# Two value products a block in place of three, and masks as 64-row products, in a transformer kernel on one core

## The edit

The high and low parts of the values now stand beside each other (17 columns: high, ones, low), so that the high exponentials meet both in one product of 17 columns; the low exponentials meet the high part in a second product of 9. The PSUM bank holds 28 blocks of 17 columns and 4 of 9; those 4 keep three products. DVE reads a block's two halves, scales each and adds them. A mask is written by two products of 64 rows by 64 columns of the array in place of one of 128 by 128: plain scores use array rows 0 to 63, turned scores rows 64 to 127. The fill products write the bank of the coming plain scores, after the wait for that bank, where they wrote unused columns of the value bank before that wait; in A1 one heat product a step is added, and the two fills more at round 2 become one more at rounds 6 and 7. Not shown: at the ends of the attention layers, the statistics, turned rows and scatters of the following layer are started at other rounds, semaphore counts follow, and `first_rows` is split in two.

```diff
+WIDE = 2 * HD + 1
+NWIDE = 28
...
-        masksb = sb("masksb", [P, 4, P], BF16)
+        masksb = sb("masksb", [P, 8, P], BF16)
...
-        vaug = [sb("vaug", [P, 2, 4, H, HD + 1], F16)[:],
-                flat[:, 10 * P:10 * P + 4 * H * (HD + 1)].bitcast(F16)
-                .rearrange("p (l t h x) -> p l t h x", l=2, t=4, h=H)]
+        vaug = [sb("vaug", [P, 4, H, WIDE], F16)[:],
+                flat[:, 10 * P:10 * P + 2 * H * WIDE].bitcast(F16).rearrange("p (t h x) -> p t h x", t=4, h=H)]
...
-                act.activation(masksb[:], masks, ACT.Copy).then_inc(s_consta, 1)
+                act.activation(masksb[:, 0:4, :], masks, ACT.Copy).then_inc(s_consta, 1)
+                for out_, in_ in ((slice(0, WIN), slice(WIN, P)), (slice(WIN, P), slice(0, WIN))):
+                    act.activation(masksb[out_, 4:8, :], masks[in_], ACT.Copy).then_inc(s_consta, 1)
...
-                            pv = PS[:, 7, 0:2 * H * (HD + 1)].rearrange("p (t h x) -> p t h x", t=2, h=H)
+                            wide = PS[:, 7, 0:NWIDE * WIDE].rearrange("p (b x) -> p b x", x=WIDE)
+                            narrow = PS[:, 7, NWIDE * WIDE:].rearrange("p (b x) -> p b x", x=HD + 1)
+                            attb = att[:].rearrange("p t (h x) -> p (t h) x", h=H)
+                            recb = rec[:].rearrange("p t h -> p (t h)")
                             dve.wait_ge(s["pv"], (i + 1) * NPV[kind])
-                            dve.reciprocal(rec[:], pv[:, :, :, HD]).then_inc(s["rec"], 1)
-                            dve.wait_ge(s["rec"], i + 1)
-                            dve.tensor_tensor(att[:].rearrange("p t (h x) -> p t h x", h=H), pv[:, :, :, 0:HD],
-                                              rec[:].unsqueeze(3).broadcast_to([P, 2, H, HD]), ALU.mult)\
+                            dve.reciprocal(recb[:, 0:NWIDE], wide[:, :, HD]).then_inc(s["rec"], 1)
+                            dve.reciprocal(recb[:, NWIDE:], narrow[:, :, HD]).then_inc(s["rec"], 1)
+                            dve.wait_ge(s["rec"], i * 4 + 2)
+                            wrec = recb[:, 0:NWIDE].unsqueeze(2).broadcast_to([P, NWIDE, HD])
+                            dve.tensor_tensor(att_l[:].rearrange("p (b x) -> p b x", x=HD), wide[:, :, HD + 1:WIDE], wrec,
+                                              ALU.mult).then_inc(s["rec"], 1)
+                            dve.tensor_tensor(attb[:, 0:NWIDE, :], wide[:, :, 0:HD], wrec, ALU.mult)\
+                               .then_inc(s["rec"], 1)
+                            dve.tensor_tensor(attb[:, NWIDE:, :], narrow[:, :, 0:HD],
+                                              recb[:, NWIDE:].unsqueeze(2).broadcast_to([P, 2 * H - NWIDE, HD]), ALU.mult)\
                                .then_inc(s["at"], 1)
+                            dve.wait_ge(s["rec"], (i + 1) * 4)
+                            attw = att[:].rearrange("p t c -> p (t c)")[:, 0:NWIDE * HD]
+                            dve.tensor_tensor(attw, attw, att_l[:], ALU.add).then_inc(s["at"], 1)
...
-                                dve.tensor_tensor(vaug[par][:, 1, 0:NV, :, 0:HD],
+                                dve.tensor_tensor(vaug[par][:, 0:NV, :, HD + 1:WIDE],
                                                   PS[:, 5, 0:NV * P].rearrange("p (t h x) -> p t h x", t=NV, h=H),
-                                                  vaug[par][:, 0, 0:NV, :, 0:HD], ALU.subtract).then_inc(s["vl"], 1)
+                                                  vaug[par][:, 0:NV, :, 0:HD], ALU.subtract).then_inc(s["vl"], 1)
...
                     def masked(bank, which):
 
-                        pe.matmul(PS[:, bank, :].rearrange("p (g k) -> p g k", g=G), identb[:],
-                                  masksb[:, which, :].unsqueeze(1).broadcast_to([P, G, P]),
-                                  start=True, stop=False, skip_group_check=True)
-
-                    def fill(count):
+                        src = bank // 2
+                        rows = slice(src * WIN, (src + 1) * WIN)
+                        for dst in range(2):
+                            out_ = slice(dst * WIN, (dst + 1) * WIN)
+                            pe.matmul(PS[out_, bank, :].rearrange("p (g k) -> p g k", g=G), identb[rows, rows],
+                                      masksb[rows, which + 4 * (src != dst), :].unsqueeze(1).broadcast_to([WIN, G, P]),
+                                      start=True, stop=False, skip_group_check=True)
+
+                    def fill(count, bank):
 
                         for _ in range(count):
-                            pe.matmul(PS[:, 7, 2 * H * (HD + 1):], identb[:],
-                                      masksb[:].rearrange("p a c -> p (a c)")[:, 0:512 - 2 * H * (HD + 1)],
+                            pe.matmul(PS[:, bank, 0:512 - 2 * H * (HD + 1)], identb[:],
+                                      masksb[:, 0:4, :].rearrange("p a c -> p (a c)")[:, 0:512 - 2 * H * (HD + 1)],
                                       start=True, stop=True)
...
+                    def scores_open(i, par, r, unread):
 
                         qt, kb, c = rounds[r]
                         if r == 0:
                             pe.wait_ge(s["qk16"], i * 4 + 4)
                         if positive(i * NR + (r - 1)):
                             pe.wait_ge(s["mx"], i * NR + (r - 1))
+                        fill(unread, r % 2)
                         if not causal or qt == kb:
                             masked(r % 2, 0 if causal else 2)
...
                         for g in range(G):
-                            at = (qt * H + 4 * g + c) * (HD + 1)
-                            o = PS[:, 7, at:at + HD + 1]
+                            b = qt * H + 4 * g + c
+                            at = b * WIDE if b < NWIDE else NWIDE * WIDE + (b - NWIDE) * (HD + 1)
                             for kb in range(qt + 1 if causal else 1):
                                 at_r = (NR * par + rounds.index((qt, kb, c))) % 8
-
-                                for n_, (hp, hv) in enumerate(((0, 0), (1, 0), (0, 1))):
-                                    pr = prob16[hp][:, at_r, g, :]
-                                    if causal:
-                                        ins = pe.matmul(o, pr, vaug[par][:, hv, kb, 4 * g + c, :],
-                                                        start=kb == 0 and n_ == 0, stop=kb == qt and n_ == 2)
+                                high, low = (prob16[part][:, at_r, g, :] for part in range(2))
+                                for w in range(1 if causal else 2):
+                                    row = slice(0, P) if causal else slice(w * WIN, (w + 1) * WIN)
+                                    v = vaug[par][:, kb if causal else 2 * qt + w, 4 * g + c, :]
+                                    o = PS[row, 7, at:at + (WIDE if b < NWIDE else HD + 1)]
+                                    if b < NWIDE:
+                                        pe.matmul(o, high[:, row], v, start=kb == 0, stop=False, skip_group_check=True)
                                     else:
-                                        for w in range(2):
-                                            ins = pe.matmul(o[w * WIN:(w + 1) * WIN, :], pr[:, w * WIN:(w + 1) * WIN],
-                                                            vaug[par][:, hv, 2 * qt + w, 4 * g + c, :],
-                                                            start=n_ == 0, stop=n_ == 2, skip_group_check=True)
+                                        pe.matmul(o[:, 0:HD + 1], high[:, row], v[:, 0:HD + 1], start=kb == 0,
+                                                  stop=False, skip_group_check=True)
+                                        pe.matmul(o[:, 0:HD], high[:, row], v[:, HD + 1:WIDE], start=False,
+                                                  stop=False, skip_group_check=True)
+                                    ins = pe.matmul(o[:, 0:HD + 1], low[:, row], v[:, 0:HD + 1], start=False,
+                                                    stop=kb == qt or not causal, skip_group_check=True)
                         ins.then_inc(s["pv"], 1)
...
                         for r in range(NR):
+                            unread = 0
                             if now and not nxt:
                                 if r < 2:
                                     heat(EARLY, 6)
                                 else:
-                                    fill(ALONE[kind])
+                                    fill(ALONE[kind], 5 if causal else 0)
                             elif now and r >= 2:
                                 if not nn and r >= NR // 2:
-                                    fill(LATE[kind])
+                                    unread = LATE[kind]
                                 elif not (causal and nn and r in place["products"]):
-                                    fill(FILL[kind] + (2 if r == 2 and not causal else 0))
```

(90 more changed lines are left out.)

## The computation

```python
x = x + 0.5 * L0_ffn(layernorm(x))      # F0
x = x + L0_attn(layernorm(x))           # A0: causal softmax(q k / sqrt(8) + alibi) v
x = x + 0.5 * L0_ffn(layernorm(x))      # F0
x = x + 0.5 * L1_ffn(layernorm(x))      # F1
x = x + L1_attn(layernorm(x))           # A1: each chunk of 64 queries, a band of 64 keys
x = x + 0.5 * L1_ffn(layernorm(x))      # F1
```

## Where the time went without the edit

| | before |
|---|---|
| time, median of 3 runs (lowest to highest) | 827.57 us (825.3 to 827.98) |
| the profiled execution: its own time / its span | 819.66 us / 817.9 us |
| busy of the span: PE / PEld / DVE / ACT / POOL | 750.1 / 575.1 / 520.6 / 396.3 / 404.9 us |
| chain that ended last: PE / DVE / issue / ACT / POOL | 70% / 11% / 8% / 4% / 3% |
| A0, 170 to 190 us: PE / DVE / ACT / POOL busy | 19.74 / 14.75 / 14.72 / 13.78 us, granted clock 1.00 |

### One profiled run, no edit

The page is one execution under the profiler, slowest core; times in us unless marked ns, Lnnn a source line. Parts: engine busy times, 40 slices in busy tenths (PEclk is TensorE's granted clock), DMA queues, the critical chain, the costliest instruction groups (busy, mean ns, idle before and its releaser), DMA issues.

```text
span 817.9 us, 22744 instructions
## 1 busy us (share of the span) xinstructions
PE 750.1 (92%) x8800; PEld 575.1 (70%) x8800; DVE 520.6 (64%) x1496; ACT 396.3 (48%) x738; POOL 404.9 (50%) x379
## 2 busy tenths in 40 slices
PE   4998988999999997989997999589999999998994
PEld 3887865676777666878873788357777777647884
DVE  6878875777777674788883455376666675633441
ACT  3455422877777763435420454146666644404441
POOL 3522341667666665643654133215555556842554
PEclk9999998999999997999999999899999998999998
DMA  8311880000000001300002111100000000022331
GB/s 275 106 42 32 309 261 1 2 2 2 2 2 2 2 3 46 110 27 27 14 14 83 35 49 48 68 1 4 4 3 2 4 2 3 22 84 37 43 42 10
DMA packets 20235, 37.36 MB, mean 46 GB/s; under 512 B 5033, under 2 KB 15026, under 8 KB 19618
## 3 DMA queue, kind: packets, MB, share of 16 engines
q1 hardware_dynamic: 14464, 29.44, 11.2%
q0 software_dynamic: 5072, 4.68, 2.9%
q10 hardware_dynamic: 594, 1.78, 0.6%
HBM read 30.16 MB, written 14.63 MB: 55 GB/s over the span
## 4 chain that ended last, share of the span: by engine, by line
PE 70%; DVE 11%; issue 8%; ACT 4%; DMA 3%; POOL 3%; SPq 1%; POOLq 0%; DVEq 0%; ACTq 0%
PE PS L1689 6%; PE PS L1487 6%; PE PS L1588 5%; PE PS L1488 4%; PE PS L2005 4%; PE PS L1489 4%; PE PS L1696 4%; PE PS L1779 4%; PE PS L1783 3%; PE PS L1986 3%; PE PS L1718 3%; PE PS L1988 3%; PE PS L1987 3%; PE PS L1483 2%; PE PS L1996 2%
## 5 line engine op out<-in xcount | busy, mean ns | idle before, releaser
L660 POOL TENSOR_TENSOR big<-stage,big 128x512 f16<-128x512 f32 x160 | 183.6, 1163 | 103.4 <-ACT stage L855 102.9
L851 ACT ACTIVATE big<-PS 128x512 f16<-128x512 f32 x160 | 95.7, 598 | 46.0 <-PE PS L1747 33.8
L1283 DVE TENSOR_REDUCE mpad<-PS 128x4 f16<-128x512 f32 x96 | 66.8, 697 | 59.5 <-PE PS L1724 47.5
L855 ACT ACTIVATE stage<-PS 128x512 f32<-128x512 f32 x160 | 96.1, 600 | 6.2 <-POOL big L660 6.0
L1689 PE MATMUL PS<-masksb,identb 128*128 128x512 bf16 x256 | 87.6, 388 | 3.1 <-DVE mpad L1283 1.1
L1588 PE MATMUL PS<-w,big 128*128 128x128 f32 x576 | 80.3, 283 | 9.6 <-DVE big L1173 9.4
L1588 PEld LDWEIGHTS PS<-w,big 128*128 128x128 f32 x576 | 72.2, 193 | 19.5 <-DVE big L1173 15.0
L1139 DVE SCALAR_TENSOR_TENSOR residual<-PS,cw,residual 128x128 f32<-128x128 f32 x288 | 80.5, 342 | 4.5 <-PE PS L1588 4.5
L798 ACT ACTIVATE big<-PS,b 128x512 f32<-128x512 f32 x72 | 49.3, 685 | 68.0 <-PE PS L1489 65.4
L1173 DVE SCALAR_TENSOR_TENSOR big<-PS,b,big 128x512 f32<-128x512 f32 x72 | 53.8, 748 | 31.6 <-ACT big L798 31.2
L498 POOL TENSOR_TENSOR rstd<-ve,halfpow 128x4 f32<-128x4 f32 (+1 forms) x32 | 28.3, 885 | 91.6 <-DVE ve L1253 56.6
(11 more groups left out here) (253 smaller groups left out, 1822.5 us busy)
## 6 DMA issues: line engine op xcount, KB each, us to landing
xs_dram<-in_c_zero SPq DMA_DIRECT2D x8, 1032.0 KB, 19.8
stage<-in_w SPq DMA_DIRECT2D x8, 512.0 KB, 3.7
last_row<-in_w_last SPq DMA_DIRECT2D x8, 512.0 KB, 3.7
q<-xs_dram SPq DMA_DIRECT2D x46, 64.5 KB, 1.8
v<-in_w SPq DMA_DIRECT2D x1, 2048.0 KB, 8.5
big<-in_wqk SPq DMA_DIRECT2D x2, 512.0 KB, 5.1
out_x<-residual SPq DMA_DIRECT2D x1, 1024.0 KB, 4.0
stage<-in_w ACTq DMA_DIRECT2D x1, 896.0 KB, 7.0
```

Of the source, the lines that this page charges most:

```text
L660: pool.tensor_tensor(prob16[1][:, at_r, :, :], prob[:, r % 2, :, :], prob16[0][:, at_r, :, :], ALU.subtract).then_inc(s["pl"], 1)
L851: act.activation(prob16[0][:, (NR * par + r) % 8, :, :], sc, ACT.Exp)
L855: act.activation(prob[:, r % 2, :, :], sc, ACT.Exp).then_inc(s["pf"], 1)
L1283: dve.tensor_reduce(dst, PS[:, r % 2, :].rearrange("p (g k) -> p g k", g=G), AX.X, ALU.max, negate=True).then_inc(s["mx"], 1)
```

## Expected

TensorE was taken to bound the kernel where the change acts. Value products 8.1 (A0) and 9.0 (A1) plus masks 5, less heat 1.5, gave about 20 us less: 808 us, 8 times in 10 between 794 and 824.

## Timing with the edit

The kernel now needs 12.9% more time.

The changed kernel takes 935.94 us (median of 4 runs, 931.85 to 946.24) against 827.78 us before (825.3 to 830.25): a ratio of 1.129, 95% interval 1.122 to 1.136. (Ratios here compare undisturbed executions alone, medians are of all.) The profiled execution spans 931.2 us at a mean granted clock of 0.793; before it was 817.9 us at 0.964.

The account below looks back on a forecast made before the run.

Parts of the forecast that it names:

- the gain of the masks: A0 and A1, plain and turned masks together: four quarter products side by side, 56 times 0.21, up to 11.8 us; 5 counted.
- The strongest way to slower: Masks: two products run in turn, 0.21 us more on some 200 slots, 43 us; about 853 us; slower overall 0.13.
- by the products: Value products on TensorE: 320 fewer in A0 save 8.1 us, 448 fewer in A1 save 9.0 us.
- the added heat: A1: one more heat product of 0.21 us in each of 7 steps, costing 1.5 us.
- the allowance for turnarounds: Masks: changing from full to quarter products may pay 0.10 us a second time, taking about half the masks' gain.
- The four more DVE operations: DVE, each step: four added operations were to fit into its idle time in A1; no cost was counted.

## Looking back

### Why the prediction was wrong

The prediction was 808 us, 794 to 824, with 0.82 on faster; the kernel took 935.94.

**The step that failed is the one it did not write: that TensorE keeps the clock.** It read a granted clock of 1.00 from a stretch of the attention layer before the change and priced every product at that, before and after. The main cause of the measured outcome is that the masks written by products of 64 rows and 64 columns, amid products of the whole array, let TensorE's clock fall from 2.4 to 1.2 GHz for much of both attention layers (mean granted clock of the run 0.964 before, 0.793 after). These layers became 112.8 us longer, of 113.3 in all. With the masks written by full products again and all else as changed, the kernel took 828.14 us (ratio to before 0.996); with the quarter masks alone put into the kernel before, 896 and 938 us. At the upper clock a step of A1 takes 20.07 us after the change and took 20.17 before, so the 36.6 us lost in A1 are the clock's, as far as its steps in full run show.

**What about a quarter product does it.** Not the added instruction: in the kernel before, a product of 8 columns over the whole array ahead of every mask gave 828.09 us at a clock of 0.96, and the same 8 columns on 64 rows by 64 columns gave 1011.62 us at 0.772, with the masks whole in both. Not merely fewer columns: leaving the fill products of the steps in full run out of the kernel before gave 811.58 us at 0.943. So the clock falls with products on quarters of the array and with the switches to and from them; each switch holds the array up for about 0.09 us in the timeline (three fills and the step to the next product take 0.38 to 0.39 us where that is a quarter product, and 0.29 to 0.30 where it is a full one), and 256 masks are written.

But the switches do not decide alone. With a full product of 512 columns ahead of each quarter mask, pure added work that takes away no switch, the kernel took 893 and 925 us at clocks of 0.969 and 0.923: the clock came back for most of both layers. So it also depends on how much work of the whole array stands between them. Whether the time lost in the switches lowers the clock, or the quarter products as such, was not separated: no run has the quarter products with fewer switches.

**The timeline before held a hint, and no more.** A full mask was followed by products on part of the array only after 0.31 us, 0.10 more than a further mask adds (0.21). The prediction saw this turnaround, took it for a matter of 0.1 us a time and halved the gain of the masks for it. It did not ask what more of such turnarounds would do to the clock; the turnarounds of before stood there at a clock of 1.00, so its rows could not tell.

**The products of the masks do run side by side.** The strongest way to slower that was named, quarter products in turn for about 853 us, was not it: the two quarters of a single mask took 0.33 us, where a full one took 0.31, and four quarters 0.34, where two full masks took 0.53. So a slower time of another size came by another way.

**At full clock nothing would have been gained in A1 either.** A step of the changed kernel at clock 1.00 took 684.41 to 704.48 us, 20.07, and before 590.34 to 610.51, 20.17. Forecast were 2.2 us less: 1.1 by the products and 1.05 by the masks, before the added heat and the allowance for turnarounds. Found were: value products 0.88 less (eight groups of 0.48 became four of 0.35 and four of 0.39), four pairs of masks 0.76 less, the first round, where the added heat stands between the two masks, 0.46 more (0.52 to 0.98), six switches from fills 0.54 more, and the other switches and masks about 0.5 more (after the query products twice 0.09, after the value projection 0.19, six single masks 0.02 each). That sums to 0.15 less, where 0.10 were measured. The allowance for turnarounds, half of the masks' gain, was too small. In A0 no step of the changed kernel ran at the upper clock, so this sum could not be taken there.

**The four more DVE operations did not fit into idle time.** DVE had 5 to 7 us of 20 idle, but not at the head of the step, where TensorE's transposes wait for its normalised rows, which stand behind the new operations. With full masks and the new value products, DVE's chain there grew from 0.72 to 1.91 us, and TensorE waited 0.68 and 0.22 us in a step of A0. The value products saved what was forecast for such a step, 1.0 us (from eight groups that took 3.74 us to eight that took 2.74), yet the step grew from 21.37 to 21.67 us; 0.90 of the 1.3 us lost again are these waits, the rest was not traced. In A1, where the chain took 1.43 us, a step fell from 20.17 to 19.85, a third of the 0.9 us forecast (1.1 by the products, less 0.21 of heat). So even this half of the change ended at 828.14 against 826.36 us: no difference.

The Trainium skill's page "TensorEngine Tiling (Array Packing)", section Key Properties, says that changing the tiling mode drains TensorE; the 0.09 us a switch agrees. The Trainium skill's page "TensorE: Matmul & The Clock Gate", Part 1, says that the clock is set by how busy TensorE has been. Taken with the profile's busy share, that rule would have kept the clock: it stood at 0.50 in stretches of 20 us that the profile shows as 20.00 us busy.

### What to carry to other kernels

Price a change to products on part of TensorE's array by the switches it makes, and by what these products may do to the clock, before counting the columns it saves. Read the granted clock of the stretch first, since a full busy share looks the same at either level, and run one such product alone in the kernel before: here 8 columns told it. To keep products of one shape together is the next thing to try; no run here did. Before adding fills or counting on them, take them out once: here that gave 2.1% (interval 0.9 to 3.3). And idle time of an engine is of use only where it lies; work put at the head of a step delays whatever queues behind it.

### What was not expected of the hardware

- One product of 64 rows by 64 columns and 8 moving columns ahead of 256 masks cost 180.9 us over the 830.74 us of before on the same chip (1011.62), and the same columns over the whole array 4.2 over 823.86 (828.09); a program can become faster by more work: 935.94 us, and 892.89 to 925.42 with 256 full products added.
- The granted clock was 0.50 through stretches in which TensorE was busy for all of the time, and stayed so for 60 us and more; in the kernel before, with full masks, the same entry into the layer had it back at 1.00 at 144 us, 8 us after it fell.
- With full masks and the rest as changed, the same addition of 224 columns on DVE took 0.86 us in the steps of A0 in full run and 0.39 in those of A1. What held it up is not shown.
